# Pairs of batch groups written out without a barrier, the next pair's first slot dealt into the closing, and attention of the first stream begun in the last slot

## The diff under test

The hardware loop becomes a Python loop inside one block, so the four pairs are written out and there is no barrier between them; the semaphores count on, and `past` gives the count that earlier pairs left. The time mix of stream 0's first layer runs, from the second pair on, between the operations of the closing of the pair before, and its transposes run beside the last expert units, from rows kept in an own tile (`first_xn`). In the last slot, TensorE and ScalarE also make stream 0's keys, values, queries and first scores. Attention's end is done per stream. The bodies of the new functions are those of the old lines; the core of the diff:

```diff
-        with nc.Fori(0, PAIRS) as pair:
-            with nc.Block() as block:
+        with nc.Block() as block:
...
+                for p in range(PAIRS):
...
+def past(name, p):
+    return ADDED[name] * p
...
+        first_xn = [inner(t) for t in sa]
...
-            for k in range(2 * LAYERS + 1):
+            for k in range(1 if p else 0, 2 * LAYERS + 1):
...
@@ TensorE, last slot @@
+                        elif channel_mix:
+                            keys_and_values(0)
+                            keep_turning(1, 3, 12)
...
+                            if not time_mix:
+                                turned(0)
...
                             features(c, m, 3)
+                            if not time_mix:
+                                queries(0)
...
                             features_out(c, m, 1)
+                            if not time_mix:
+                                scores_by_query(0, 0)
...
@@ TensorE, end of attention @@
                         if b < ROWS - 1:
                             scores_by_query(0, b + 1)
+                        else:
+                            heads_joined(0)
                         weighted(1, b)
...
-                    keep_turning(1, 3, 18)
+                    keep_turning(0, 3, 8)
...
+                        if j == 0:
+                            heads_joined(1)
+                            turned_tokens(0)
+                            up(0, [0])
+                            router(0)
+                            keep_turning(1, 3, 12)
+                            turned_tokens(1)
+                            up(0, [1])
+                            router(1)
...
@@ TensorE, last expert units and closing @@
                                 gate(u + 1)
+                            if (j, u) == (ROUNDS - 1, UNITS - 2) and p < PAIRS - 1:
+                                turned_rows(p + 1, 0, 0)
...
+                    if p < PAIRS - 1:
+                        key(p + 1, 0, 0)
+                        value(p + 1, 0, 0)
+                        receptance(p + 1, 0, 0)
+                        keep_turning(0, 0, 80)
+                        time_mixed(p + 1, 0, 0)
...
@@ ScalarE, last slot and closing @@
                             normed_h(p, c, m, 2)
+                            if not time_mix:
+                                keys_kept(0)
+                                tokens_kept(0)
...
                             relu(c, m, 3)
+                            if not time_mix:
+                                queries_kept(0)
                             square(c, m, 0)
                             square(c, m, 1)
+                            if not time_mix:
+                                values_kept(0)
...
+                    if p < PAIRS - 1:
+                        normed_h(p + 1, 0, 0, 1)
+                        key_and_receptance(p + 1, 0, 0)
+                        decays(p + 1, 0, 0)
+                        inverse_of(p + 1, 0, 0)
...
@@ VectorE, start of attention @@
+                    maxima(0, 0)
+                    normed(1, xa, x).then_inc(sig["xn"][1], 1)
+                    maxima_to_blocks(0, 0)
+                    bias_parts(1)
...
@@ VectorE, closing @@
                             variances(s, x, RMS_EPS, rms=True)
+                        if j == ROUNDS - 1 and p < PAIRS - 1:
+                            arguments(p + 1, 0, 0)
...
                         variances(s, x, EPS)
+                    if p < PAIRS - 1:
+                        n_cv = numerators(p + 1, 0, 0)
                     for s in both:
-                        normed(s, xn, x).then_inc(sig["xn"][s], 2)
-            nc.all_engine_barrier(sems_to_clear=range(used[0].num, used[-1].num + 1))
+                        normed(s, xn, x).then_inc(sig["xn"][s], 1)
+                    if p < PAIRS - 1:
+                        gated(p + 1, 0, 0, n_cv)
+                        dve.wait_ge(sig["xn"][0], past("xn", p + 1))
+                        rows_added(p + 1, 0, 0)
+        nc.all_engine_barrier(sems_to_clear=range(used[0].num, used[-1].num + 1))
```

More of the change, by code:

```diff
@@ L202, in load_x @@
         def load_x(sp, s, first):
[L203 removed]
+            sp.dma_start(x0[s][:, :, :], xs[first:first + ROWS, :, :].rearrange("b t c -> t b c")).then_inc(
                 sig["x_loaded"][s], 16)
@@ L336, in network, with _ @@
         nc.all_engine_barrier(sems_to_clear=range(used[0].num, used[-1].num + 1))
-        with nc.Fori(0, PAIRS) as pair:
-            with nc.Block() as block:
-                both = range(STREAMS)
-                @block.sync
-                def _(sp):
-                    for s in both:
-                        first = pair * (STREAMS * ROWS) + s * ROWS
-                        sp.dma_start(ctxs[s][:, :], ctxT[:, bass.ds(first * P, N)]).then_inc(
+        with nc.Block() as block:
+            both = range(STREAMS)
+            @block.sync
+            def _(sp):
+                for p in range(PAIRS):
+                    for s in both:
+                        first = ROWS * (STREAMS * p + s)
+                        if p:
+                            sp.wait_ge(sig["vT"][s], past("vT", p))
+                            sp.wait_ge(sig["probs"][s], past("probs", p))
+                        sp.dma_start(ctxs[s][:, :], ctxT[:, first * P:first * P + N]).then_inc(
@@ L356, in _ @@
+                        sp.wait_ge(sig["cv"][s], past("cv", p + 1))
+                        sp.dma_start(brow[s][:, :], bias_rows[:, first * P:first * P + N]).then_inc(
                             sig["bias_loaded"][s], 16)
+                    if p < PAIRS - 1:
+                        for s in both:
+                            sp.wait_ge(sig["var"][s], past("var", p) + 2 * LAYERS)
+                            load_x(sp, s, ROWS * (STREAMS * (p + 1) + s))
                     for s in both:
-                        sp.wait_ge(sig["var"][s], 2 * LAYERS)
@@ L360, in _ @@
[L360 to L365, removed]
-                                     ).then_inc(sig["stored"][s], 16)
-                    for s in both:
-                        sp.wait_ge(sig["stored"][s], 16)
@@ L370, in _ @@
-                @block.gpsimd
-                def _(pool):
+                        first = ROWS * (STREAMS * p + s)
+                        sp.wait_ge(sig["xn"][s], past("xn", p + 1))
+                        sp.dma_start(out[first:first + ROWS, :, :].rearrange("b t c -> t b c"), xn[s][:, :, :]
+                                     ).then_inc(sig["stored"][s], 16)
+                for s in both:
+                    sp.wait_ge(sig["stored"][s], past("stored", PAIRS))
+            @block.gpsimd
@@ L374, in _ @@
+            def _(pool):
+                for p in range(PAIRS):
                     norms = 2 * LAYERS + 1 + ROUNDS + 1
                     order = []
-                    for time_mix, channel_mix in slots():
+                    for time_mix, channel_mix in slots(0):
                         order += [part[0] for part in (time_mix, channel_mix) if part]
@@ L390, in _ @@
                             root(s)
-                        if n < 2:
+                        if n < 2 and p < PAIRS - 1:
                             for s in both:
-                                ahead_root(pool, s, n + 1)
-                @block.tensor
-                def _(pe):
+                                ahead_root(pool, s, past("next_var", p) + n + 1)
+            @block.tensor
+            def _(pe):
+                for p in range(PAIRS):
                     def transposes(s, src, bank):
@@ L426, in features_out @@
                     def features_out(c, m, f):
-                        pe.wait_ge(sig["squared"][c], FF * m + f + 1)
+                        pe.wait_ge(sig["squared"][c], past("squared", p) + FF * m + f + 1)
                         return token_major(c, kf[c][:, f, :], W[:, LAYER_W * m + WCV + f, :], 1, f == 0, f == FF - 1)
[L430 to L476, removed]
@@ L486, in _, with queries @@
                         transposes(s, xn, 0).then_inc(sig["xT"][s], 1)
-                    for s in both:
-                        pe.wait_ge(sig["h"][s], 2 * LAYERS + 1)
+                    def queries(s):
+                        pe.wait_ge(sig["h"][s], past("h", p) + 2 * LAYERS + 1)
                         product(s, WXH[:, 0, :], xT[s][:, :], 1).then_inc(sig["qT"][s], 1)
@@ L551, in weighted @@
                         last.then_inc(sig["pv"][s], 1)
-                    scores_by_query(0, 0)
+                    for time_mix, channel_mix in slots(p):
+                        if channel_mix and time_mix:
+                            keep_turning(time_mix[0], 3, 22)
+                        elif channel_mix:
+                            keys_and_values(0)
+                            keep_turning(1, 3, 12)
+                        if time_mix:
+                            s, l = time_mix
+                            turned_rows(p, s, l)
+                        if channel_mix:
```

(157 more changed lines are left out.)

365 lines of the change are left out of this document (176 added, 189 removed).

## What the kernel has to compute

```python
x0 = x
x = layernorm(x) * ln0_w + ln0_b
for l in range(4):
    h = layernorm(x) * ln1_w[l] + ln1_b[l]          # time mix
    k, v, sr = Wk @ mix(h, tmk), Wv @ mix(h, tmv), sigmoid(Wr @ mix(h, tmr))   # mix: h and h one token before
    x = x + Wo @ (sr * wkv(time_decay, time_first, k, v))                      # wkv: a scan over the tokens
    h = layernorm(x) * ln2_w[l] + ln2_b[l]          # channel mix
    kf = square(relu(Wck @ mix(h, cmk)))
    x = x + sigmoid(Wcr @ mix(h, cmr)) * (Wcv @ kf)
x = layernorm(x0 + x)
x = layernorm(x + attention(x, ctx, bias))          # softmax over 128 keys, 16 heads
y = x
for j in range(2):                                  # experts: top 2 of 6, and 2 shared
    y = rms_norm(y + experts(y, j)) * norm_w[j]
x = layernorm(x + y)
```

## The kernel as it stood

| | |
|---|---|
| median of 3 runs | 1689.77 us (1688.66 to 1695.17) |
| the profiled execution | 1687.24 us, span 1685.6 us |
| granted TensorE clock over the span | 0.958 |
| TensorE products busy | 1417.4 us (84%) |
| VectorE busy | 1068.1 us (63%) |
| ScalarE busy | 774.2 us (46%) |
| GpSimd busy | 133.6 us (8%) |

### One profiled run, no edit

The page is one execution under the profiler, slowest core; times in us unless marked ns, Lnnn a source line. Parts: engine busy times, 40 slices in busy tenths (PEclk is TensorE's granted clock), DMA queues, the critical chain, the costliest instruction groups (busy, mean ns, idle before and its releaser), DMA issues. The chain is left out here.

```text
span 1685.6 us, 26401 instructions
## 1 busy us (share of the span) xinstructions
PE 1417.4 (84%) x10640; PEld 1000.9 (59%) x10640; DVE 1068.1 (63%) x2861; ACT 774.2 (46%) x1170; POOL 133.6 (8%) x140
## 2 busy tenths in 40 slices
PE   0999988899499997799949998879876999978985
PEld 0766666565367775655536666565544776656553
DVE  4777754565577784467467777445665777554665
ACT  3466543535255554354426554435423556443542
POOL 2000000010100000000010000000010000000001
PEclk9999989999799998999979999899997999989998
DMA  4000000000000000000010000000001000000000
GB/s 160 1 1 1 1 26 2 1 1 1 27 1 1 1 7 20 2 1 1 1 27 1 1 1 7 20 2 1 1 1 27 1 1 1 9 18 2 1 1 13
DMA packets 14760, 16.48 MB, mean 10 GB/s; under 512 B 2190, under 2 KB 11804, under 8 KB 14492
## 3 DMA queue, kind: packets, MB, share of 16 engines
q1 hardware_dynamic: 13564, 9.35, 2.0%
q10 hardware_dynamic: 1056, 5.24, 0.8%
HBM read 12.49 MB, written 2.10 MB: 9 GB/s over the span
## 5 line engine op out<-in xcount | busy, mean ns | idle before, releaser
L421 PE MATMUL ps<-CONST 128*128 128x128 f32 x2128 | 253.1, 277 | 0.0
L421 PEld LDWEIGHTS ps<-CONST 128*128 128x128 f32 x2128 | 248.4, 194 | 2.4 <-issue 1.9
L382 POOL TENSOR_TENSOR rstd<-veps,HALF 128x4 f32<-128x4 f32 x96 | 99.1, 1032 | 1233.1 <-DVE veps L820 1070.1
L400 PE MATMUL ps<-CONST,xn 128*128 128x128 f32 x320 | 53.1, 292 | 140.9 <-DVE xn L855 102.3
L652 ACT ACTIVATE hp<-ps,VECS 128x512 f32<-128x512 f32 x64 | 49.3, 777 | 252.6 <-PE ps L400 252.6
L938 DVE TENSOR_REDUCE smax<-ps 128x16 f32<-128x2048 f32 x32 | 73.3, 2292 | 91.5 <-PE ps L510 91.5
L410 PE MATMUL ps<-mk,W 128*128 128x512 f32 x256 | 122.3, 623 | 9.5 <-DVE mk L843 9.5
L400 PEld LDWEIGHTS ps<-CONST,xn 128*128 128x128 f32 x320 | 35.0, 144 | 155.7 <-DVE xn L855 102.9
L405 PE MATMUL ps<-W,kf 128*128 128x128 f32 x1024 | 124.1, 275 | 0.0
L410 PE MATMUL ps<-mr,WE 128*128 128x512 f32 x256 | 121.2, 596 | 0.0
L405 PEld LDWEIGHTS ps<-W,kf 128*128 128x128 f32 x1024 | 119.2, 192 | 0.0
(11 more groups left out here) (168 smaller groups left out, 2555.5 us busy)
## 6 DMA issues: line engine op xcount, KB each, us to landing
W<-wl ACTq DMA_DIRECT2D x4, 832.0 KB, 5.7
x<-xs SPq DMA_DIRECT2D x10, 256.0 KB, 4.0
ctxs<-ctxT SPq DMA_DIRECT2D x8, 256.0 KB, 3.3
kf<-bias_rows SPq DMA_DIRECT2D x8, 256.0 KB, 2.9
out<-xn SPq DMA_DIRECT2D x8, 256.0 KB, 2.3
WE<-we ACTq DMA_DIRECT2D x1, 1536.0 KB, 9.0
ROWB<-rows SPq DMA_DIRECT2D x1, 268.0 KB, 5.5
kf<-wx ACTq DMA_DIRECT2D x1, 192.0 KB, 7.6
```

The source lines that it names most:

```text
L382: nc.gpsimd.tensor_tensor(rstd[s][:, :], veps[s][:, :], HALF[:, :], ALU.pow).then_inc(sig["rstd"][s], 1)
L400: last = nc.tensor.transpose(ps[s][:, bank, b * P:(b + 1) * P], src[s][:, b, :], IDENT)
L421: nc.tensor.matmul(ps[s][:, bank, 0:P], IDENT, IDENT, start=True, stop=True)
```

## Measured

The kernel now needs 3.6% less time.

The changed kernel took 1629.09 us (median of 4 runs, 1624.88 to 1632.62) against 1689.22 us (median of 4): ratio 0.9638, 95% interval 0.9604 to 0.9672. It is 60 us faster. The profiled execution took 1631.79 us, its span is 1630.0 us, 55.6 us less than that of the kernel before.

The account below looks back on a forecast made before the run. No engine is full; one chain through VectorE, TensorE, ScalarE and GpSimd sets the pace. Seams 44, early attention 26 and its end 10 sum to 80 us: 1689.8 to 1610, forecast 1614 us, 8 in 10 between 1588 and 1645.

Parts of the forecast that it names:

- 14.8 us a seam: Between a pair's last normalization and the next pair's first scan: all 14.8 us saved at three seams, 44 us.
- deals the slot's work between the operations of the closing: At the seam: at most 13.8 us of VectorE work dealt out; VectorE still does it, so no saving counted.
- writing out the loop adds nothing: Loop of four pairs: written out, each engine still runs the same work, so nothing was added to the saving.
- early start: Stream 0's attention begun in the last slot: maxima 8.5 us earlier, less 2 us charged; 6.5 us, four times, 26 us.
- staggered end: Stream 0's attention closed while stream 1 weights values: half of VectorE's 4.8 idle us recovered, four times, 10 us.
- The way to end slower: TensorE's clock stays low from seam through first slots and attention: 20 to 25 us lost per pair, about 1700 us; slower 0.03.
- Some new in-order wait: Place not named: a likely new wait in an in-order queue, for which the forecast was 1614 instead of 1610 us.

## Afterwards

### Why the prediction was right, and which term was mis-sized

**The main cause.** The kernel is 60 us faster chiefly because the next pair's first products no longer wait for the end of the closing. Measured from VectorE's last mean square to the variances of the next first slot, a seam fell from 37.5 to 22.6 us, 44.8 us for three; VectorE, which sets its length, was idle for 16.4 us of it before and for 3.1 us after. The prediction counted 14.8 us a seam, the whole stretch between the last normalization and the next scan; 14.9 us came.

**What in the seam paid.** The prediction said that the change takes out the barrier, makes products early and deals the slot's work between the operations of the closing. With the slot put whole behind the closing the kernel took 1628.55 us, the same, and a seam 22.8 us: dealing out is worth 0.25 us. VectorE has the same work either way, 19.5 us of the 22.6 and 19.7 us of the 22.8, so it waits for 3.1 us in both orders. With a barrier of all engines and the wait for the store put back between the pairs that kernel took 1656.9 us and a seam 32.4 us, so 9.6 us of the 14.9 are these two: behind them transposes, activation, products and copy run one after the other with VectorE idle (9.67 us in the first seam), without them they run during the closing.

**Where it was wrong without harm.** It said that writing out the loop adds nothing, since each engine runs the same work. With the loop alone written out, the kernel before took 1676.89 us, 10.9 us less, and a seam 34.5 us: the loop's end costs 3.0 us a pair. These lie inside the 14.8 us that had been counted, so the sum did not suffer. "Advanced Engine Details and Errata" of the Trainium skill (Control Flow Timing) gives a branch some 51 ns; the 3.0 us are far more, and what else the loop's end holds no run here separates. The other 2 us of the seam (34.5 to 32.4 us) go with the first rows normalized ahead, 1.1 us of VectorE, and with semaphores that count on; these were not tried apart.

**The term that was mis-sized: attention.** The prediction gave 6.5 us a pair for its early start and 2.5 us for its staggered end, 36 us in all. With attention put back into the old order the kernel took 1642.06 us, so as it runs this part gives 13 us. The step that failed is that the 8.5 us by which the first maxima come earlier, less 2 us for the added work, were carried through to the end of attention as if all that follows kept its time. The maxima did come 8.5 us earlier, counted from the last slot's variances. But in the first pair the first exponentials came only 5.2 us earlier, the last slot was 0.7 us longer, and the staggered end gave 1.7 us (11.4 us from the last exponentials to the last variances before, 9.7 us after). Together last slot and attention took 90.8 to 90.9 us in every pair before; after, they took 84.2, 86.0, 86.0 and 90.8 us, so 16.4 us of the 36 were won there.

Two things stand in the way, and how much each costs was not measured apart. One is a new in-order wait: the first exponentials start 3.0 us after their scores are done (3.6 us in the last pair), behind the queries of the other stream and a table load in ScalarE's queue; before, it was 0.1 us. The other is TensorE's clock, which is what differs between the four pairs: 1.00 in the last slot of the first, 0.92 in the two that follow, 0.84 in the last, whose attention also runs its first 20 us at 0.66. The kernel before had a lowered clock there too, 0.91 in every last slot and 0.82 and 0.67 in the 20 us behind it. In the pair where the new order's clock was no better than that, it won nothing.

With 33 dummy products a pair put into three idle gaps of TensorE the kernel took 1610.5 us, 18.6 us less, and last slot and attention took 84.1, 82.6, 82.6 and 82.6 us: 6.7 us won in the first pair and 8.3 us in the others, near the 9 us that were summed up. So with the gaps filled last slot and attention win 31.6 us instead of 16.4. That this comes near the forecast is in part luck: the 8.3 us hold a clock that the kernel before did not have. Its last slot, 18.6 us at 0.91, took 16.9 us at 1.00 in the kernel with only the loop written out, and what dummies would win in the old order was not tried.

**It gave back in the expert rounds too.** The two rounds grew by 8.6 us, although their work hardly changed. Most of it goes with the clock, and one place shows how. The last unit of the first round, before and then after (same instructions, same 1.27 us gap in front):

```profile
364.26 2.05 PE L405 MATMUL ps<-WE,kf 128*128 128x128 f32 x16 [1.27 <-DVE kf L1036]
366.24 2.05 PE L638 MATMUL ps<-BDOWN,hi 14*128 14x128 f32 x16
```

```profile
354.25 2.86 PE L433 MATMUL ps<-WE,kf 128*128 128x128 f32 x16 [1.27 <-DVE kf L1185]
357.04 3.78 PE L724 MATMUL ps<-BDOWN,hi 14*128 14x128 f32 x16
```

Before, the granted clock stayed at 1.00 (2.4 GHz) over the gap; after, it was 0.50 (1.2 GHz) from 357 to 363 us, and the 4.0 us of products became 6.6 us; in the first 6 us of the second round it was still 0.87. With the gaps filled, this one among them, the first rounds took 244.7 us instead of 249.5. New work, two normalizations and four transposes ahead, is the small part: with the old attention the second round, which holds it, took 61.72 us in the first two pairs against 61.28 us.

**The way to end slower did not come.** It was that TensorE's clock falls at the seam for want of work and stays low through slots and attention, 20 us or more a pair. With the 80 dummies of the closing taken out the clock at the seam fell to 0.68 and the kernel still took 1626.4 us. The seam is VectorE's, and one output product at half rate, 2.08 against 1.06 us, is all that it sees; slots 2 to 8 took 2.9 us more in all four pairs together.

**The sum.** The forecast was 1614 us with a range of 1588 to 1645 us against 1629.1 us: right in direction and kind, 15 us too hopeful. The seams came as counted, attention did not. "Some new in-order wait" was named as a reserve of 4 us, and one did come; the clock, named only as a tail, should have been a term of its own.

### What to carry to other kernels

A barrier between iterations costs less by itself than by what it forbids: price the chain of first steps that other engines could run during the last stage (here 9.6 us with the wait for the store, of which 3.4 us lie between the last work and the first), and write the loop out before any finer dealing. Where one engine sets the pace through a stretch, sharing out the order of its work wins little as long as its inputs are there early. When a change moves work on TensorE, list the idle gaps in the stage, old ones too, read the granted clock behind each, and price the products there at the half-rate clock: 33 dummy products a pair won 18.6 us here, the move of attention itself 13 us. And follow an early start to the first instruction that still waits: the maxima came 8.5 us earlier, the exponentials 5.2 us.

### What was unexpected of the hardware

The same program text met the same gap at another time and got another clock. In the kernel whose first slot stands whole behind the closing, these are the same sixteen products in the first expert rounds of its first three pairs:

```profile
362.16 2.05 PE L433 MATMUL ps<-WE,kf 128*128 128x128 f32 x16 [1.26 <-DVE kf L1174]
...
755.67 2.86 PE L433 MATMUL ps<-WE,kf 128*128 128x128 f32 x16 [1.28 <-DVE kf L1174]
...
1151.44 2.68 PE L433 MATMUL ps<-WE,kf 128*128 128x128 f32 x16 [1.28 <-DVE kf L1174]
```

Behind 1.3 us of idle time they took 2.05 us in one pair and 2.86 and 2.68 us in the next two, and the four last slots of the changed kernel had clocks of 1.00, 0.92, 0.92 and 0.84. "TensorE: Matmul & The Clock Gate" of the Trainium skill (Part 1) says that the chip's watch over TensorE's activity runs freely and does not restart with a kernel; that fits these traces, but no run here shifted a gap alone. Adding 33 products a pair to the busiest engine made the kernel 18.6 us faster.
